# A 16-slot attention pipeline in fp32r passes: one filling step ahead of the turns, interleaved output products, and the last products in the score banks

### Which function is being tuned?

```python
# layer 0, for x and the encoder states ctx, 16 heads of 32 features, H = 512
x = x + attention(split(ln(x) @ w_qkv + b_qkv), mask_self) @ w_ao + b_ao
x = x + attention(ln(x) @ w_q + b_q, ctx @ w_kv + b_kv, mask_cross) @ w_co + b_co
x = x + gelu(ln(x) @ w1 + b1) @ w2 + b2                      # w1 is 512 x 2048
# attention: softmax(q k^T / sqrt(32) * mask - 10000 * (1 - mask)) v
# layer 1, one head of 512 features
x = x + alpha * (softmax((x @ wq.T) @ (ctx @ wk.T).T / sqrt(512)) @ (ctx @ wv.T)) @ wo.T
```

### What was edited?

In each slot the portion of filling ahead of the two late turns becomes one matmul instead of three, and the portion between them and the slot's own first turn grows from 4 to 6 up to 6 to 9; the total of a slot stays or falls by one or two. The self-attention's two output products draw nine matmuls, then three to six of the next product, then their last three. Most hooks move by a place or a slot. The last slot is written out by itself on all three engines: the contexts of slot 14 come ahead of slot 15's own turns. `turn_rows(2)` goes from the middle of `last_v 0` to after the last turns. `cross_out 1`, `last_v 2`, `last_v 3` and the last turned rows use score banks 0 to 3, and `last_v 2` is made after the last contexts instead of before them.

```diff
-         ("last_k", 3, 7), ("cross_out", 0, 6), ("rows", 2, 6), ("last_v", 0, 7), ("last_v", 1, 6), ("last_v", 2, 7),
-         ("cross_out", 1, 6), ("last_v", 3, 7), ("rows", 3, 6)]
+         ("last_k", 3, 7), ("cross_out", 0, 6), ("last_v", 0, 7), ("last_v", 1, 6), ("rows", 2, 7), ("cross_out", 1, 0),
+         ("last_v", 2, 1), ("last_v", 3, 2), ("rows", 3, 3)]
...
-GAPS = [(0, 12, 5, 7), (3, 6, 4, 5), (3, 6, 4, 5), (3, 6, 4, 5), (3, 4, 3, 5), (3, 5, 4, 5), (3, 4, 5, 5), (3, 6, 3, 5),
-        (3, 2, 3, 3), (3, 5, 4, 5), (3, 4, 5, 5), (3, 6, 3, 5), (3, 6, 4, 5), (3, 4, 3, 3), (3, 5, 4, 5), (3, 4, 2, 2)]
+GAPS = [(0, 12, 5, 7), (1, 9, 4, 4), (1, 9, 4, 4), (1, 9, 4, 4), (1, 8, 3, 3), (1, 9, 4, 3), (1, 8, 5, 3), (1, 9, 3, 4),
+        (1, 7, 2, 1), (1, 9, 4, 3), (1, 8, 4, 3), (1, 8, 3, 4), (1, 8, 4, 3), (1, 7, 3, 2), (1, 6, 3, 1)]
...
             cut_contexts(14)
             power_of(3)
+            add_bias(2, 1)
             rests("w2_0")
-            add_bias(2, 1)
             for name in ("w1_1", "w1_2", "w1_3", "last_out"):
                 rests(name)
 
...
@@ -520,47 +520,43 @@
                     act.wait_ge(ctx_lo, s - 1)
                 act.activation(scaled[:, s % 2], scale_bank, ACT.Copy).then_inc(scale_done, 1)
 
-            def after_takes(s):
-
-                if s == 3:
-                    round_keys("cross_k", 2)
-                elif s == 15:
-                    round_values(1)
-
             def after_first(s):
 
-                if s == 2:
-                    round_keys("cross_k", 1)
-                elif s == 12:
-                    round_keys("last_k", 2)
-                elif s in (6, 10, 14):
-                    round_rows((6, 10, 14).index(s))
+                if s in (6, 10):
+                    round_rows((6, 10).index(s))
 
             def after_second(s):
 
-                if s in (1, 3):
-                    round_keys("cross_k", 0 if s == 1 else 3)
+                if s in (1, 2, 3):
+                    round_keys("cross_k", {1: 0, 2: 1, 3: 3}[s])
                 elif s == 8:
                     round_chunk("last_k", 0)
                     round_chunk("last_k", 1)
+                elif s == 12:
+                    round_keys("last_k", 2)
 
             def after_third(s):
 
                 if s in (7, 11):
                     round_queries(0 if s == 7 else 1)
-                elif s in (9, 10, 12):
-                    round_keys("last_k", {9: 0, 10: 1, 12: 3}[s])
-                elif s == 14:
-                    round_values(0)
+                elif s in (9, 10):
+                    round_keys("last_k", s - 9)
 
             def after_fourth(s):
 
-                if s == 4:
+                if s == 2:
+                    round_keys("cross_k", 2)
+                elif s == 4:
                     make_away(CROSS, 0)
                 elif s == 8:
                     round_chunk("last_k", 2)
                     round_chunk("last_k", 3)
+                elif s == 9:
                     make_away(CROSS, 1)
+                elif s == 12:
+                    round_keys("last_k", 3)
+                elif s == 14:
+                    round_values(0)
 
             act.wait_ge(eps_set, 1)
             load_table(ACT.Sqrt)
...
@@ -585,12 +581,11 @@
             act.wait_ge(far_set, 1)
             make_away(SELF, 0)
             make_away(SELF, 1)
-            for s in range(SLOTS):
+            for s in range(SLOTS - 1):
                 u = s * GH
                 if s:
                     take(u - 2)
                     take(u - 1)
-                after_takes(s)
                 exponent(u)
                 after_first(s)
                 exponent(u + 1)
@@ -603,16 +598,28 @@
                 if s:
                     take_scales(s - 1)
                 after_fourth(s)
-            take(UNITS - 2)
-            take(UNITS - 1)
+            u = (SLOTS - 1) * GH
+            take(u - 2)
+            take(u - 1)
+            exponent(u)
+            take_scales(SLOTS - 2)
+            exponent(u + 1)
+            take(u)
+            take(u + 1)
+            exponent(u + 2)
+            exponent(u + 3)
+            take(u + 2)
+            take(u + 3)
+            round_values(1)
             take_scales(SLOTS - 1)
 
             act.wait_ge(ctx_done, SLOTS)
             act.wait_ge(ctx_lo, SLOTS - 1)
             act.activation(queries[:, G - 1, HI, tokens(QT - 1)], scaled[:, (SLOTS - 1) % 2], ACT.Copy).then_inc(ctx_hi, 1)
-            round_values(2)
+            round_rows(2)
             load_table(ACT.Gelu_apprx_tanh)
             round_block("w2_0")
+            round_values(2)
             round_rows(3)
             round_values(3)
             for m in range(M):
@@ -757,17 +764,13 @@
...
@@ -757,17 +764,13 @@
                     rest_of_rows(0)
                 elif s == 10:
                     rest_of_rows(1)
-                elif s == 14:
-                    rest_of_rows(2)
-                elif s == 15:
-                    rest_of_values(1)
+                elif s == 13:
+                    rest_of_keys("last_k", 3)
 
             def in_the_middle(s):
 
                 if s == 0:
                     take_values(SELF, 2)
-                elif s == 2:
-                    rest_of_keys("cross_k", 1)
                 elif s == 4:
                     take_values(CROSS, 0)
                 elif s == 5:
@@ -782,20 +785,13 @@
                     moments(1)
                 elif s == 11:
                     query_rows(1)
-                elif s == 12:
-                    rest_of_keys("last_k", 2)
-                elif s == 13:
-                    residual(CROSS, 0)
-                    moments(2)
 
             def at_the_end(s):
 
                 if s == 0:
                     take_values(SELF, 3)
-                elif s == 1:
-                    rest_of_keys("cross_k", 0)
-                elif s == 3:
-                    rest_of_keys("cross_k", 3)
+                elif s in (1, 2, 3):
+                    rest_of_keys("cross_k", {1: 0, 2: 1, 3: 3}[s])
                 elif s == 5:
                     take_values(CROSS, 1)
                     normalise(0)
...
@@ -811,11 +807,12 @@
                 elif s == 11:
                     rest_of_queries(1)
                 elif s == 12:
-                    rest_of_keys("last_k", 3)
+                    rest_of_keys("last_k", 2)
                 elif s == 13:
+                    residual(CROSS, 0)
+                    moments(2)
+                elif s == 14:
                     normalise(2)
-                elif s == 14:
-                    rest_of_values(0)
 
             def round_chunk(name, c):
                 n = BLOCKS.index(name)
...
@@ -879,16 +876,30 @@
                 at_the_end(s)
                 if s:
                     scale_contexts(s - 1)
+            u = (SLOTS - 1) * GH
+            invert(SLOTS - 2)
+            apply_mask(u)
+            apply_mask(u + 1)
+            add_away(u)
+            apply_mask(u + 2)
+            add_away(u + 1)
+            scale_contexts(SLOTS - 2)
+            apply_mask(u + 3)
+            add_away(u + 2)
+            add_away(u + 3)
+            rest_of_values(0)
             invert(SLOTS - 1)
+            rest_of_values(1)
             scale_contexts(SLOTS - 1)
 
             dve.wait_ge(ctx_hi, SLOTS)
             dve.tensor_tensor(queries[:, G - 1, LO, tokens(QT - 1)], scaled[:, (SLOTS - 1) % 2],
                               queries[:, G - 1, HI, tokens(QT - 1)].bitcast(F32), ALU.subtract).then_inc(ctx_lo, 1)
-            rest_of_values(2)
+            rest_of_rows(2)
             residual(CROSS, 1)
             moments(3)
             normalise(3)
+            rest_of_values(2)
             rest_of_rows(3)
             rest_of_values(3)
             for m in range(M):
@@ -1018,8 +1029,12 @@
...
@@ -1018,8 +1029,12 @@
                 for g in range(G):
                     yield from project("cross_k", g, enc, S)
                 yield from rows_by_features("cross_v", 0, enc_tile)
-                yield from rows_by_features("self_out", 0, ctx_tile)
-                yield from rows_by_features("cross_v", 1, enc_tile)
+                output = rows_by_features("self_out", 0, ctx_tile)
+                yield from islice(output, 9)
+                second = rows_by_features("cross_v", 1, enc_tile)
+                yield from islice(second, 6)
+                yield from output
+                yield from second
                 third = rows_by_features("cross_v", 2, enc_tile)
                 yield from islice(third, 5)
                 turn_rows(0)
...
@@ -1031,8 +1046,12 @@
                 turn_queries(0)
                 yield
                 yield from fourth
-                yield from rows_by_features("self_out", 1, ctx_tile)
-                yield from project("last_k", 0, enc, S)
+                output = rows_by_features("self_out", 1, ctx_tile)
+                yield from islice(output, 9)
```

(33 more changed lines are left out.)

### What did one profiled run look like?

How to read it: one execution, slowest core, us unless ns; L and a number is a source line. 1 busy time by engine, 2 the same in 40 slices (tenths; PEclk the granted TensorE clock), 3 DMA queues, 4 the chain that set the end, 5 groups by cost and what they waited for, 6 DMA issues and landing times.

```text
span 272.7 us, 5393 instructions; the slowest of 8 cores (269.4 to 272.7 us)
## 1 busy us (share of the span) xinstructions
PE 241.8 (89%) x2008; PEld 195.1 (72%) x2008; DVE 178.5 (65%) x395; ACT 156.4 (57%) x346; POOL 123.3 (45%) x183
## 2 busy tenths in 40 slices
PE   0099999999998999889999978888699999999996
PEld 0087987777666767656776756666598989979795
DVE  1679629866787968877896789735367749552422
ACT  2282667766966577686866666766244754562320
POOL 1099699972085300191865628622950522080000
PEclk9999999999999999999999999999689999999999
DMA  6964893356201301004504040040046364000002
GB/s 73 349 234 137 278 280 158 99 249 153 81 2 19 137 1 42 0 2 154 118 0 157 2 154 4 0 156 1 5 151 233 130 256 154 0 4 0 0 2 77
DMA packets 6074, 27.63 MB, mean 101 GB/s; under 512 B 800, under 2 KB 1056, under 8 KB 3360
## 3 DMA queue, kind: packets, MB, share of 16 engines
q1 hardware_dynamic: 6048, 27.28, 31.2%
HBM read 26.76 MB, written 0.52 MB: 100 GB/s over the span
## 4 chain that ended last, share of the span: by engine, by line
PE 68%; DVE 10%; ACT 9%; issue 7%; DMA 3%; POOL 1%; SPq 0%; DVEq 0%; ACTq 0%
PE ps L983 14%; PE ps L1174 9%; PE ps L965 9%; PE ps L1092 9%; PE ps L1185 8%; PE ps L1078 4%; ACT tile L502 4%; PE ps L1114 4%; DMA xr<-in_x 3%; PE ps L1229 2%; ACT pT L512 2%; PE ps L1240 2%; PE ps L1211 2%; DVE xT L855 2%; PE ps L1101 1%
## 5 line engine op out<-in xcount | busy, mean ns | idle before, releaser
L273 POOL TENSOR_TENSOR w<-staged,w 128x256 fp32r<-128x256 f32 x108 | 84.6, 811 | 48.9 <-ACT w L452 35.0
L512 ACT ACTIVATE pT<-ps 128x512 f32<-128x512 f32 x64 | 36.5, 596 | 38.4 <-PE ps L1092 38.2
L502 ACT ACTIVATE tile<-tile,least 128x512 f32<-128x512 f32 x64 | 45.9, 719 | 2.7 <-DVE least L735 2.5
L724 DVE SCALAR_TENSOR_TENSOR ps<-ps,mask 128x512 f32<-128x512 f32 x64 | 42.8, 692 | 4.1 <-PE ps L1078 4.0
L1092 PE MATMUL ps<-ident,tile 128*128 128x128 f32 x256 | 36.7, 276 | 6.5 <-ACT tile L502 5.1
L735 DVE CUSTOM_DVE_ANT_0 tile<-ps,away 128x512 f32<-128x512 f32 x64 | 42.4, 681 | 0.0
L1092 PEld LDWEIGHTS ps<-ident,tile 128*128 128x128 f32 x256 | 29.3, 140 | 17.8 <-ACT tile L502 13.4
L452 ACT ACTIVATE w<-staged 128x512 fp32r<-128x512 f32 x52 | 28.6, 622 | 5.3 <-DMA staged<-in_weights 2.8
L1174 PEld LDWEIGHTS ps<-xT,w 128*128 128x128 f32 x192 | 27.5, 211 | 2.9 <-DVE xT L716 1.8
L1174 PE MATMUL ps<-xT,w 128*128 128x256 f32 x192 | 28.0, 302 | 1.6 <-DVE xT L716 1.6
L983 PE MATMUL ps<-w,enc 128*128 128x512 f32 x96 | 28.4, 414 | 0.6 <-DVE xT L716 0.6
(11 more groups left out here) (99 smaller groups left out, 348.4 us busy)
## 6 DMA issues: line engine op xcount, KB each, us to landing
staged<-in_weights SPq DMA_DIRECT2D x20, 1024.0 KB, 5.7
staged<-in_enc SPq DMA_DIRECT2D x1, 1024.0 KB, 6.9
bias_out<-in_rows SPq DMA_DIRECT2D x3, 256.0 KB, 5.4
xr<-in_x SPq DMA_DIRECT2D x2, 256.0 KB, 5.3
xh<-in_x SPq DMA_DIRECT2D x2, 256.0 KB, 7.7
bias_v<-in_rows SPq DMA_DIRECT2D x2, 256.0 KB, 10.1
mask<-in_mask_self SPq DMA_DIRECT2D x1, 512.0 KB, 7.8
norm_s<-in_rows SPq DMA_DIRECT2D x2, 256.0 KB, 6.5
```

What stands on the lines that cost most here:

```text
L273: last = pool.tensor_tensor(block_part(n, LO)[:, c, first:first + PIECE], staged[:, n % STAGES, c, first:first + PIECE], block_part(n, HI) ...
L502: act.activation(tile[:, u % TILES], tile[:, u % TILES], ACT.Exp, scale=-1.0, bias=least[:, u % TILES:u % TILES + 1], accum_out=rowsum[:, ...
L512: act.activation(pT[:, u % P_HEADS], turn_bank(u).rearrange("p (k q) -> p k q", k=KT), ACT.Copy)\
L724: dve.scalar_tensor_tensor(score_bank(u), score_bank(u), -float(HD) ** -0.5, mask[:, t], ALU.mult, ALU.mult).then_inc(masked, 1)
```

### How fast was the old version?

| what | value |
|---|---|
| median of the timed runs | 274.78 us |
| the profiled execution's own time | 274.49 us |
| its span on the slowest core (core 3) | 272.7 us |
| spans of the eight cores | 269.4 to 272.7 us |
| mean granted TensorE clock by core | 0.987 to 1.000 |
| TensorE busy | 241.8 us (89%) |
| VectorE, ScalarE, GpSimd busy | 178.5, 156.4, 123.3 us |

### What was predicted before the run?

The prediction took TensorE to bound the touched stretch, 40 to 195 us, about a tenth idle. Waits of 1.8, 1.3 and 1.6 us sum to 4.7; with 0.3 of clock, 274.8 less 5.0 gives 269.8 us, range 265.8 to 274.2.

### Did it help?

New time over old: 0.9651, so faster.

The changed kernel takes 264.76 us (264.42 to 265.20, 4 runs) against 274.72 us: the ratio is 0.9651, 95% interval 0.9627 to 0.9674, so 3.5% faster: 9.6 us by the ratio, 10.0 us by the medians. One of the four executions of before took 287.78 us, in a slower state of the chip, and has no part in the ratio. The profiled execution took 264.58 us, its slowest core (core 4) spans 262.8 us, and the eight cores 259.9 to 262.8 us at a granted clock of 0.998 to 1.000.

The account below looks back on a forecast made before the run.

Parts of the forecast that it names:

- first two steps: Slots: 1.8 us off TensorE's waits for the exponent, and 1.3 us off its waits for the contexts' low part.
- The exponent's wait: Ahead of a slot's first turn, ten times, 5.1 us in all: 1.8 us goes, including what the moved hooks loosen.
- a floor for the exponent: Scores end at 58.08, three VectorE steps at about 60.2, exponent began at 60.41: only some 0.2 us of each wait goes.
- The output products' wait: An output product waits twice for the contexts' last low part, 1.8 us; other matmuls standing there win 1.3 us.
- The end: Tail: twelve last_v 2 matmuls fill TensorE's 1.6 us wait for normalised rows; the 1.6 us wait for their low part stays.
- the last slot even: Last slot's new order: counted as no gain, as three fewer fillings leave as much idle time.
- The clock: At the MLP's first matmuls: a half clock after idle time cost about 2.9 us, of which 0.3 us is counted.
- the comparison with later matmuls: MLP's first 36 matmuls took 7.21 us where three times 1.43 is 4.3, so half clock cost about 2.9 us.
- The other side: Late turns wait for scaled contexts, cover shrinking by two matmuls: 0.5 us more in each of 14 slots, giving 276.5 us.
- The hooks: Moved hooks loosen the waits for the exponent; counted inside the 1.8 us, with no size of their own.

### Why the prediction came out too small

The kernel became 3.5% faster, 274.72 to 264.76 us, where 269.8 us (265.8 to 274.2) was predicted. The largest single cause that a run isolates is the split of the filling (the projections and output products drawn matmul by matmul) within a slot: with the old split put back, all else as changed, the kernel took 268.12 us, so 3.3 of the 10 us hang on it. By stretches, the slots 0 to 14 became 6.2 us shorter net of the work that left them, where the prediction's first two steps have 3.1 us; slot 15 and the end up to the MLP 2.8 us net, where it has 1.6; and from the MLP's start on the slowest core needs 1.7 us less, where it has 0.3. That is 10.7 us; the changed kernel's slowest core loses some 0.9 us of it, with a start later by 0.3 and a slot 0 longer by 0.6 us.

- **The exponent's wait, taken at 1.8 us: the step that failed.** The prediction saw that the two late turns come sooner, found a floor for the exponent in VectorE's three steps, and gave each of ten waits 0.2 us (which is 2.0 us already, so the 1.8 has nothing left for the hooks). The floor is there, and the exponent came 0.3 us sooner: it starts 3.0 us instead of 3.3 us behind the slot's first score matmul. Slot 8's wait fell by that, from 0.97 to 0.68 us, but slots 1 and 2, which show no such wait, became 0.26 us shorter too. What the step left out is where the filling stands. Ahead of the first turn it was 9 in sum (3 and 6) and became 10 (1 and 9), and in slots 4 to 6 and 8 to 10 it became two or three more; nearly all that was added stood behind the second turn before. There it held up the contexts and the next scores, which head the next mask, minimum and exponent; ahead of the first turn it stands in a wait. A floor under the exponent says how early the exponent can be, not how long TensorE must idle for it: that is the exponent's time less the work put ahead of it. With the old split in the changed kernel TensorE waits 4.1 us for the exponent and with the new one 1.0 us, and the slots are 3.75 us shorter. The two halves stand in for each other: the sooner late turns alone take 2.7 us off the slots, the moved filling alone 2.5 us (and 2.5 us off the time of the kernel before), and either one undone costs at most 0.6 us of time where both cost 3.3 us.
- **The output products' wait, taken at 1.3 us: right in size.** Drawn whole again, they cost 1.2 us. It is less simple than foretold: of the waits removed, more than half came back as longer waits for the scaled contexts in the next slots (net 0.6 us where the clock stayed full), and the rest is a fall of the clock that came behind the longer wait on three cores.
- **The end, taken at 1.6 us with the last slot even: mis-sized.** From the last contexts to the MLP the time went from 9.6 to 10.5 us with 2.8 us more work in it: 1.9 us, near the 1.6. The last slot itself, counted as even, went from 12.0 to 10.9 us up to the end of its contexts; with 0.7 us less filling and 0.4 us more turns that is 0.9 us net. And the step's reason was incomplete: with `last_v 2` alone put behind the last contexts, on the kernel before, the time didn't move (274.60 us), as slot 15 then ran out of filling and idled instead. In the changed kernel slots 10 to 14 hand nine filling matmuls on to it. How much of the last slot's 0.9 us is its new order wasn't tried.
- **The clock, taken at 0.3 us of 2.9: too small.** Before, the clock of six of eight cores fell to half for 3.4 or 6.8 us at 191 to 194 us, during the second of the two waits ahead of the MLP or within 1 us behind it; the slowest core was one of them. From the MLP's start to the kernel's end it took 78.6 us, a core with full clock 77.1, and the slowest core after the change 76.9. The fall cost 1.5 us. It is less than 2.9 because the comparison with later matmuls was the wrong one: at full clock the MLP's first 36 matmuls took not 4.3 us but 5.7 us in the kernel before (core 5), with a wait of 0.9 us for their results' low part in it, against 7.21 us without such a wait at half clock. The new end took the fall away: with the old end it came on 11 of 16 cores (the kernel before, and the one with only the filling moved), and with `last_v 2` behind the last contexts on none of 56, in seven profiled kernels.
- **The other side, up to 0.5 us in each of 14 slots for the scaled contexts (by its own terms 276.8 us, not 276.5): it came, in three slots.** Slots 6, 9 and 10 wait 0.9, 0.6 and 1.5 us, where before they waited 0.2 us in all; in slot 15 this wait fell from 1.0 to 0.3 us. In slots 6 and 10 VectorE makes two steps of the layer norm, of 0.75 us each, ahead of the product that the late turns wait for. It held back the gain and didn't eat it.
- **The hooks, taken as loosening: partly a gain, partly a condition.** With the old split in the changed kernel, slot 3 is still 0.6 us shorter than before, by a hook moved out from between the takes and the exponent; with the new split that hook costs only 0.15 us. With the hooks of slots 0 to 14 back the kernel took 268.33 us, and most of that is one: the residual of the cross attention in the middle of slot 13, which with the new portions would wait 1.8 us for a product made four matmuls later (slot 13 grew by 2.45 us). In the kernel before it waited 1.0 us there, and TensorE 1.0 us behind it; moved to the end of the slot, it gives that back.

The parts can't be added: 3.3, 1.2 and 3.6 us by undoing split, interleaving and hooks, and 2.8 us net at the end, are more than the 10 us, since each is measured with the others in place. Of the slots' 6.2 us net, 3.75 are the split. The rest, some 2.5 us, is read from the traces of the kernel before and of the changed one with the old split, and no run separates it: 0.6 us in slot 3 (the rounding hook), 1.0 in slot 13 (the residual), 0.6 in slot 14 (the wait for turned rows, which are now turned at the end) and 0.4 in slots 5, 6, 9 and 10 (the interleaving, less what the scaled contexts cost).

The trace of before showed where to look, but not the whole size. The Trainium skill, page "Perfetto Trace Analysis", section "Identifying the Most-Contended Engine", warns that a matmul busy share is no good measure of the distance to the limit, because pipelined instructions look smaller in the trace. This case agrees: in slots 1 and 2 all idle time of TensorE in the trace is under 0.1 us a slot before and none after, and yet they went from 8.53 to 8.26 us.

### What carries over to other kernels?

In a software pipeline, read for every portion of filler work not only what it covers but what it delays: put it in front of the instruction that waits, and not in front of the one that heads the next round's chain; two such shifts may cover for each other, so that each looks worthless when it is undone alone, and only undoing both shows their worth. Filling an idle stretch with work taken from another stretch gains only if that one can do without it. And when the amount of filler ahead of a helper changes, move the helper's hook with it.

### What did the runs show of the hardware?

The granted clock had only two levels in the profiles of all nine kernels, 1.0 and 0.5 of full (2.4 and 1.2 GHz). The Trainium skill, page "TensorE: Matmul & The Clock Gate", section "What's actually happening", names the same two states and says that the choice follows how busy the engine has been. The trace agrees: inside the kernels the falls came behind or during the longest waits. But the outcome is not the same on every core. The kernel before, its slowest core (3) and then core 5, in the same two stretches (stretch, its length, busy us and count of PE, PEld, DVE, ACT and POOL, granted clock, DMA share, GB/s):

```profile
190.00:195.00 5.00, 1.78 (x9) 1.37 (x9) 2.51 (x4) 1.08 (x2) 5.00 (x7) 0.83 0.01 2
195.00:200.00 5.00, 5.00 (x26) 5.00 (x25) 0.74 (x2) 0.91 (x3) 2.68 (x4) 0.50 0.47 161
```

```profile
190.00:195.00 5.00, 1.78 (x12) 1.17 (x11) 2.71 (x4) 1.08 (x2) 5.00 (x7) 1.00 0.00 2
195.00:200.00 5.00, 4.08 (x33) 3.88 (x33) 2.87 (x5) 3.03 (x6) 4.47 (x6) 1.00 0.42 138
```

TensorE is busy 1.78 us of the first stretch on both, and the clock fell on one and not on the other. With the residual back in the middle of slot 13, the wait of 2.3 us behind it made the clock fall on seven of eight cores; with the output products drawn whole, a wait of 1.8 us in slot 9 did on three of eight. The waits of up to 1.6 us that the changed kernel keeps did on none in the profiled execution up to its last 2 us (in three others one or two cores show a mean of 0.992 or 0.993), but the same 1.5 us wait in slot 10 did on one of eight cores of the kernel with the old hooks. Since the slowest of eight cores is the time, a wait that makes the clock fall on some cores can cost more than its own length: 1.5 us more ahead of the MLP.
